# Local contexts multiplied in their bank, and norms, statistics and loads moved

## The edit

In the local attention the copy of the context bank is gone: VectorE multiplies CTX by the inverse sums straight from PSUM, one step after the slice's last products, before that step's mask. ScalarE makes logarithm and exponential one after the other, ahead of the step's score exponential (before, one stood ahead of it and one behind). All waits for the copy are now waits for the multiplication. The statistics of the layer norm after the local attention come 5 steps after their products and not 3, the norm step 2 later, the first transposes 1 later; one small job (`ln`, head pair 3, q) moves to the last step of the first part, and six tile loads are spread over six steps. In the opening, tiles 1 and 3 are normalised by VectorE, and ScalarE's first function is called on a constant before data is there. In the outer loop's heads 4 to 6 the order of the small jobs and output products changes.

```diff
@@ outer_jobs
-    gap = 1 if g < 4 else 2
     if g >= 4:
-        jobs = jobs[:4] + more[:2] + jobs[4:6] + more[2:4] + jobs[6:]
-        more = more[4:]
-    return (jobs + more[:1] + [("n", g + 1, "k"), ("n", g + 1, "q")] + more[1:1 + gap]
-            + [("mb", g + 1)] + more[1 + gap:])
+        return (jobs[:4] + more[:2] + jobs[4:6] + more[2:4] + jobs[6:7] + more[4:5] + jobs[7:]
+                + [("n", g + 1, "k"), more[5], ("n", g + 1, "q"), more[6], ("mb", g + 1), more[7]])
+    return (jobs + more[:1] + [("n", g + 1, "k"), ("n", g + 1, "q")] + more[1:2]
+            + [("mb", g + 1)] + more[2:])
@@ local_pieces
-    first = spread(heads(l), LAST_HEADS, 4.9, size, lambda j: 0)
+    first = spread(heads(l) + [("ln", l, 3, "q")], LAST_HEADS, 4.9, size,
+                   lambda j: LAST_HEADS - 1 if j == ("ln", l, 3, "q") else 0)
...
-        return NLU - 6 - LAST_HEADS
-    last = [("ln", l, 3, "q")] + output_tiles(l, 0) + output_tiles(l, 1) + slice_transposes(l, 0)
+        return NLU - 5 - LAST_HEADS
+    last = output_tiles(l, 0) + output_tiles(l, 1) + slice_transposes(l, 0)
@@ norm_step
-    return [m for m in range(NLU) if ("lwo", l, 3, 1) in LENDED[l][m]][0] + 4
+    return [m for m in range(NLU) if ("lwo", l, 3, 1) in LENDED[l][m]][0] + 6
@@ tensor: products_l (and the same in the waits for the banks elsewhere)
                     if r == 0 and m > 0:
-                        e.wait_ge(*cev_dve(l, m - 1))
-                        e.wait_ge(*dinv_act("log", l, m - 1))
+                        e.wait_ge(*ctx_dve(l, *UNITS[m - 1][0:2]))
@@ scalar: opening
-            e.wait_ge(*set_pool())
+            e.wait_ge(*set_pool("eps"))
+            e.activation(few[:, 0:1], eps[:, 0:1], AF.Ln)
+            e.wait_ge(*set_pool("edge"))
...
-                if t < NT:
+                if t < NT and t not in (1, 3):
@@ scalar: local attention
                     for k in ENDS:
                         if products_step(k) == m - 1:
-                            logs_l(l, k)
+                            inverse_l(l, k)
                     e.wait_ge(*score_pe(l, m))
...
                                  AF.Exp, bias=negL).then_inc(*exp_act.next(l, m))
-                    for k in ENDS:
-                        if products_step(k) == m - 1:
-                            powers((l, k), slice_number(k))
@@ vector: opening
+                if t in (0, 2):
+                    e.wait_ge(*root_act("a", t + 1))
+                    e.wait_ge(*stat_dve("a", t + 1))
+                    if t == 2:
+                        e.wait_ge(*tra_pe(1))
+                    e.tensor_scalar(xb[1], x_in8[t + 1], mv[:, 2 * t + 2:2 * t + 3],
+                                    rs[:, t + 1:t + 2], ALU.subtract, ALU.mult).then_inc(
+                        *norm_dve.next("a", t + 1))
+                elif t + 1 < NT:
                     minus_mean("a", t + 1)
@@ vector: local attention
                 for m in range(NLU + 4):
+                    for k in ENDS:
+                        if products_step(k) == m - 1:
+                            p, s = UNITS[k][0:2]
+                            e.wait_ge(*dinv_act(l, k))
+                            tt(ctxl(p, s * 512, 512), CTX, den_raw[slice_number(k) % 2],
+                               ALU.mult)._wait_ge(*ctx_pe(l, k)).then_inc(
+                                *ctx_dve.next(l, p, s))
                     if m < NLU:
                         mask(l, m)
-                    for k in ENDS:
-                        if products_step(k) == m - 2:
-                            p, s = UNITS[k][0:2]
-                            normalise_here((l, p, s), (l, k), ctxl(p, s * 512, 512),
-                                           slice_number(k))
                     for job in LENDED[l][m] if m < NLU else []:
                         lay(job)
...
-                    for k in ENDS:
-                        if products_step(k) == m:
-                            before = before_slice(k)
-                            evict_context((l, k), (l, k), (
-                                slice_number(k) % 2,
-                                ctx_dve(l, *UNITS[before][0:2]) if before is not None else None))
-                    for job in LENDED[l][m - 3] if m >= 3 else []:
+                    for job in LENDED[l][m - 5] if m >= 5 else []:
                         if job[0] == "lwo" and job[3] == 1:
                             shifted_stats(l, job[2])
@@ sync: local attention
-                    if m == LAST_HEADS + 1:
+                    if m == LAST_HEADS + 3:
                         e.wait_ge(*rope_dve("qk", ("lqk", l, 3, "q", 3)))
-                        for t in range(3, 9):
-                            load_n(t)
+                    if LAST_HEADS + 3 < m <= LAST_HEADS + 9:
+                        load_n(m - LAST_HEADS - 1)
```

More of the change, by code:

```diff
@@ L329, in local_pieces @@
 def local_pieces(l):
-    first = spread(heads(l), LAST_HEADS, 4.9, size, lambda j: 0)
+    first = spread(heads(l) + [("ln", l, 3, "q")], LAST_HEADS, 4.9, size,
+                   lambda j: LAST_HEADS - 1 if j == ("ln", l, 3, "q") else 0)
     def soonest(job):
-        if job[0] == "ln":
-            return 0
         if job[0] == "lwo":
             return products_step(end_of(3, job[2] // 4)) + 3 - LAST_HEADS
-        return NLU - 6 - LAST_HEADS
-    last = [("ln", l, 3, "q")] + output_tiles(l, 0) + output_tiles(l, 1) + slice_transposes(l, 0)
+        return NLU - 5 - LAST_HEADS
+    last = output_tiles(l, 0) + output_tiles(l, 1) + slice_transposes(l, 0)
     return first + spread(last, NLU - LAST_HEADS, 4.4, size, soonest)
@@ L656, in tile_ready, with normed_a @@
             return (hT_dve if t in DVE_TR else hT_act)("tr", t)
+        def normed_a(t):
+            return norm_dve("a", t) if t in (1, 3) else xb_act("a", t)
         def slice_ready(l, s):
@@ L677, in bank @@
                     elif cp == 0:
-                        e.wait_ge(*cev_dve(l, NLU - 1))
+                        e.wait_ge(*ctx_dve(l, 3, 3))
                     else:
@@ L798, in tensor @@
             for t in range(NT):
-                e.wait_ge(*xb_act("a", t))
+                e.wait_ge(*normed_a(t))
                 if t >= 2:
@@ L1446, in vector @@
             for t in range(NT + 2):
-                if t + 1 < NT:
+                if t in (0, 2):
[7 more added lines that the diff above has]
+                elif t + 1 < NT:
                     minus_mean("a", t + 1)
@@ L1801, in gpsimd @@
             e.memset(eps[:, 0:1], 1e-5)
-            e.memset(eps[:, 1:2], 1e-24)
-            e.memset(upper[:, :, 0:1], 0.0).then_inc(*set_pool.next())
+            e.memset(eps[:, 1:2], 1e-24).then_inc(*set_pool.next("eps"))
+            e.memset(upper[:, :, 0:1], 0.0).then_inc(*set_pool.next("edge"))
             e.wait_ge(*xin[1](1))
@@ L1941, in sync @@
                 if t >= 8:
-                    e.wait_ge(*xb_act("a", t - 8))
+                    e.wait_ge(*normed_a(t - 8))
                     e.wait_ge(*stat_dve("a", t - 8))
```

## What the kernel has to compute

```python
x = x + outer_attention(layernorm(x))          # 16 heads, head size 64, 3D rope, full softmax over 2048 keys
x = x + ffn(layernorm(x))                      # two layers of:
def layer(x):
    h = shift_token(x)                         # upper half of the features comes from the token before
    q, k, v = split(h @ wqkv)                  # 8 heads of 64
    q, k = rotary_xpos(l2norm(q) * qs, l2norm(k) * ks)
    x = x + local_attention(q, k, v) @ wo      # windows of 512, looks one window back
    h = layernorm(shift_token(x)) * lg + lb
    a, g = split(h @ w1 + b1)                  # 2 x 2730
    return x + (a * gelu(g)) @ w2 + b2
```

## Baseline

| | |
|---|---|
| time, median of 3 | 2147.69 us |
| the profiled execution's own time / its span | 2144.2 / 2142.7 us |
| TensorE matmuls busy | 2007.1 us (94%) |
| ScalarE, VectorE busy | 1123.6 us (52%), 936.4 us (44%) |
| TensorE idle in 780 to 960 us (local attention, first layer) | 32.2 us, granted clock 0.93, 0.87, 0.83 in 780-880, 880-920, 920-960 |
| TensorE idle in 1565 to 1655 us (the second layer's) | 23.3 us, granted clock 0.76 in 1565-1615, 0.91 in 1615-1655 |
| TensorE's waits in the opening for the normalised tiles (L803) | 22.5 us in 11 |
| ScalarE's first table load, after the first statistics | 1.28 us, at 6.37 us |

### One profiled run, no edit

The page is one execution under the profiler, slowest core; times in us unless marked ns, Lnnn a source line. Parts: engine busy times, 40 slices in busy tenths (PEclk is TensorE's granted clock), DMA queues, the critical chain, the costliest instruction groups (busy, mean ns, idle before and its releaser), DMA issues.

```text
span 2142.7 us, 33648 instructions; the slowest of 8 cores (2126.2 to 2142.7 us)
## 1 busy us (share of the span) xinstructions
PE 2007.1 (94%) x11264; PEld 786.6 (37%) x11264; DVE 936.4 (44%) x1939; ACT 1123.6 (52%) x1377; POOL 196.7 (9%) x213
## 2 busy tenths in 40 slices
PE   5899999999999899679999999999977999999999
PEld 3322222222223443234444444444322444444443
DVE  5645445455556668665221122115857522112211
ACT  6699999988989579664220112116976331001200
POOL 0000000000000002401111000230000111210111
PEclk9999999999999999889999999999979999999999
DMA  7511011333266424457765344231445677444423
GB/s 220 79 36 20 18 26 26 85 82 64 75 160 210 159 50 110 144 182 172 130 109 138 95 76 79 90 119 31 120 124 181 174 155 121 138 141 76 73 78 118
DMA packets 96405, 229.55 MB, mean 107 GB/s; under 512 B 34962, under 2 KB 35474, under 8 KB 95348
## 3 DMA queue, kind: packets, MB, share of 16 engines
q1 hardware_dynamic: 72916, 151.18, 22.2%
q0 software_dynamic: 22320, 74.46, 20.4%
q10 hardware_dynamic: 1008, 1.77, 0.3%
HBM read 242.62 MB, written 50.58 MB: 137 GB/s over the span
## 4 chain that ended last, share of the span: by engine, by line
PE 81%; DVE 5%; ACT 5%; issue 4%; DMA 3%; SPq 1%; DVEq 0%; ACTq 0%; POOLq 0%
PE P L988 15%; PE SP L963 13%; PE SP L969 13%; PE SP L864 7%; PE P L832 6%; PE P L698 6%; PE P L740 5%; PE P L850 3%; PE SP L747 2%; PE P L725 2%; PE P L759 2%; PE P L704 2%; ACT s_RG L1245 1%; PE SP L931 1%; PE P L907 1%
## 5 line engine op out<-in xcount | busy, mean ns | idle before, releaser
L1121 ACT ACTIVATE s_RG<-SP,s_few 128x1024 bf16<-128x1024 f32 x512 | 551.9, 1114 | 65.9 <-PE SP L864 30.3
L1276 ACT ACTIVATE s_RAW<-SP,s_b 128x512 bf16<-128x512 f32 x168 | 114.8, 687 | 495.8 <-PE SP L963 495.8
L1744 DVE SCALAR_TENSOR_TENSOR s_RG<-SP,s_b,s_RAW 128x512 bf16<-128x512 f32 (+1 forms) x176 | 131.5, 750 | 439.0 <-PE SP L969 411.8
L963 PE MATMUL SP<-s_R,s_RQ 128*128 128x512 bf16 x1344 | 317.4, 378 | 5.0 <-ACT s_R L1205 3.5
L969 PE MATMUL SP<-s_R,s_RQ 128*128 128x512 bf16 x1344 | 317.4, 378 | 0.0
L988 PE MATMUL P<-s_RV,s_RG 128*128 128x512 bf16 x1024 | 231.9, 379 | 6.8 <-DVE s_RG L1744 6.8
L1334 DVE TENSOR_TENSOR s_XT<-s_XT,P 128x512 f32<-128x512 f32 x136 | 92.7, 683 | 313.0 <-PE P L988 282.4
L864 PE MATMUL SP<-s_RQ 64*128 64x512 bf16 x1024 | 201.2, 389 | 6.7 <-ACT s_RG L1121 6.5
L963 PEld LDWEIGHTS SP<-s_R,s_RQ 128*128 128x128 bf16 x1344 | 130.0, 97 | 163.8 <-issue 6.9
L969 PEld LDWEIGHTS SP<-s_R,s_RQ 128*128 128x128 bf16 x1344 | 130.7, 97 | 159.4
L1245 ACT ACTIVATE s_RG<-SP,s_few 128x1024 bf16<-128x1024 f32 (+3 forms) x152 | 156.2, 1041 | 55.8 <-PE SP L931 55.6
(11 more groups left out here) (147 smaller groups left out, 2070.7 us busy)
## 6 DMA issues: line engine op xcount, KB each, us to landing
s_RQ<-w POOLq DMA_DIRECT2D x88, 512.0 KB, 5.3
s_XT<-xs SPq DMA_DIRECT2D x38, 512.0 KB, 3.7
xs<-s_XT SPq DMA_DIRECT2D x28, 512.0 KB, 2.8
s_RG<-x SPq DMA_DIRECT2D x16, 512.0 KB, 18.1
s_RG<-rns SPq DMA_DIRECT2D x32, 256.0 KB, 4.5
xs<-s_RT SPq DMA_DIRECT2D x16, 512.0 KB, 3.0
s_RV<-w POOLq DMA_DIRECT2D x32, 256.0 KB, 8.0
s_RX<-x1s SPq DMA_DIRECT2D x16, 512.0 KB, 4.4
```

What stands on the lines that cost most here:

```text
L963: ins = e.matmul(P[2 * (i % 2) + 1], w1_sb(ms * NU + u, 1, c), hT(c, lo, 512), start=c == 0, stop=c == 7)
L1121: e.activation(E_o[n % 4], SP2[n % 2], AF.Exp, bias=negB[:, g % 2:g % 2 + 1], scale=0.125).then_inc(*exp_act.next("o", n))
L1276: e.activation(gg[i % 2], P[2 * (i % 2) + 1], AF.Gelu, bias=b1[:, NU + u:NU + u + 1])._wait_ge(*w1_pe("g", l, i)).then_inc(*gelu_act.next( ...
L1744: e.scalar_tensor_tensor(gh(u, sl * 512, 512)[0:rows, :], P[2 * (i % 2)][0:rows, :], b1[0:rows, u:u + 1], gg[i % 2][0:rows, :], ALU.add, A ...
```

## Forecast, written ahead of the run

TensorE, busy 94% of the span, was taken as the bound, so only its idle time or clock counts. Terms 8.5 - 5 - 1.5 - 1.5 gave 0.5 us slower, about 2148 us, rounded to 2147 us, range 2137 to 2157 us.

## Measured

Slower: a run takes 0.74% more time than it did.

| | before | changed |
|---|---|---|
| time, median of 6 | 2149.89 us | 2161.52 us |
| ratio to before, 95% interval | | 1.0074, 1.0059 to 1.0088 |
| slowest core's span in the profiled execution | 2142.7 us | 2158.5 us |
| TensorE matmuls busy in it | 2007.1 us | 2006.1 us |
| VectorE, ScalarE busy | 936.4, 1123.6 us | 918.7, 1125.9 us |

The change costs 0.74%, some 16 us; the forecast was 2147 us, range 2137 to 2157 us. Ratios and single times here are those of executions in which no die ran longer at a lower clock, while the medians in the table are over all six, of which two of before were such slower ones, and so lie only 11.6 us apart.

The account below looks back on a forecast made before the run.

Parts of the forecast that it names:

- The chain of 1.9 us in place of 0.7 to 1.0 us: Local attention, eight boundaries without projection pieces: next products wait for logarithm, exponential and multiplication, start 0.95 us later; about 7.5 us lost.
- Elsewhere there is room: Other local attention boundaries: projection pieces leave enough room, 3.5 us against a chain of 1.9 us; 1 us added.
- VectorE's relief: Local attention: VectorE loses 16 copies of 0.68 us per layer, so output products wait less for additions; 5 us back.
- Statistics and norms two steps later: Local attention: their later place counted with the dropped copies as relief for VectorE, within the same 5 us.
- The opening: Kernel start: 1.28 us table load leaves the path, two of sixteen norms go to VectorE; input loads soon bind; 1.5 us saved.
- The outer loop: Outer loop: the reordered jobs save 1.5 us.

## Review

### Why the prediction was wrong

**The main cause.** Most of the time is lost because the local attention's context bank is set free later: with the multiplication in the bank alone, put into the kernel before, the kernel was 1.006 (1.0041 to 1.0079) times as long, against 1.0074 (1.0059 to 1.0088) with the whole change, and with the copy restored in the changed kernel it took 2143.69 and 2145.26 us, close to before. TensorE fills that bank, and the next slice may not start until it has been read. The reader was a copy of 0.68 us that ran beside ScalarE's logarithm. It became a multiplication that first needs logarithm (0.60 us) and exponential (0.63 us). With the multiplication alone the gaps between a slice's last sums and the next one's products grew from 91.9 to 112.5 us over both layers, and the two local attentions by 13.0 us. ScalarE's new order is part of that change and has a smaller share of its own, told below.

The prediction's sum came to 0.5 us slower (the 2147 us that it was rounded to lie 0.7 us under the 2147.69 us of before). Point by point:

- *The chain of 1.9 us in place of 0.7 to 1.0 us, at the eight boundaries of steps 38 to 54, 7.5 us.* Right in mechanism, and nearly in size: with the multiplication alone those gaps grew by 7.9 us, steps 37 to 55 took 8.3 us more over both layers, and one chain read row by row was 0.98 us longer. In the whole changed kernel those gaps grew by 11.0 us and the steps took 10.1 us more, 3 us of them by a place in VectorE's queue that had no term (the last point).
- *Elsewhere there is room, 1 us.* This is the step that failed. With the multiplication alone the other 22 gaps grew by 12.7 us; steps 0 to 37 took 3.0 us more and steps 65 to 75 4.7 us more (2.5 and 5.9 us in the changed kernel). Two readings of the trace before that it stood on were wrong. TensorE's 11 waits for the copy, 12.8 us, were said to mark the eight boundaries, but only seven of them stand there, with 4.9 us; the two after the slices of step 65 have 6.7 us, and two after those of step 70 1.3 us. And the boundary with 3.5 us of room that was to stand for the stretch with projection pieces is that of step 55, whose gap is filled by output products. After step 65 the copy itself stood behind statistics that had waited for a transfer, and the multiplication, one step further back in that queue, met more of them: the gap grew from 4.81 to 6.99 us in the first layer and from 4.14 to 6.54 us in the second. Between the slice of step 32 and the next there are but two pieces, in step 35, and between that of step 70 and the next none: the gaps after the slices of steps 32 and 70 were 1.24 to 1.77 us before, shorter than the new chain, and grew to 2.24 to 2.80 us. After step 8 the chain starts late, since ScalarE takes up the logarithm only 2.3 us after the sums (changed kernel, second layer); with the multiplication alone the gap grew from 3.60 to 4.54 us.
- *ScalarE's order.* It had no term. With the exponential of the sums ahead of the score exponential, and nothing else changed, the kernel was 1.002 (1.001 to 1.0031) times as long, about 4 us. By difference, some 9 of the 13 us of the multiplication are the wait for the bank; this split is worked out, not measured in one run.
- *VectorE's relief, 5 us back.* Mis-sized. The copies did go (936.4 to 918.7 us busy), but with the multiplication alone steps 55 to 65, where output products wait for additions, took only 2.4 us less over both layers, and 2.7 us less in the changed kernel. There the output products still waited 16.1 us for additions, 17.7 us before, so a busy VectorE was not what they mostly waited for.
- *Statistics and norms two steps later* were counted as relief only. In the changed kernel they shorten the gap of step 65 (3.73 against 6.99 us with the multiplication alone), but TensorE's transposes then wait 9.1 us for the lower norms, 1.9 us before. With statistics and norms put back where they had been, and nothing else, the changed kernel's ratio was 1.0065 (1.0045 to 1.0085), not to be told from 1.0074; with the copy put back and the norms left late, steps 65 to 75 took 5.4 us more than before. The multiplication alone costs 4.7 us there and both together 5.9 us, so the two costs do not add up. No relief came from this move.
- *The opening, 1.5 us.* Mis-sized. The first transpose came 1.36 us earlier, the fifth 0.16 us, and the outer attention's first score exponential 0.3 us, which a kernel with the old opening reached as early (83.7 us, against 83.9 us before and 83.6 us changed). By the seventh tile VectorE's statistics waited for the input transfer in both kernels, 4.8 us before and 3.9 us after.
- *The outer loop, 1.5 us.* Not found. The changed kernel reached the local attention 2.5 us late, and kernels with the old outer loop 1.8 and 2.3 us late in their own profiles. The part between the two local attentions took 2.7 us more and the part behind them 1.4 us more; no run explains these.
- *A change of places that had no term.* The scaling of the queries of head pair 3 had moved one step up in VectorE's queue and the context's reader one step down, so they changed places, and the reader waited out a transfer. With the scaling put behind the multiplication the gap fell from 6.40 to 3.20 us. The Trainium skill, "PSUM — Partial Sum Buffer", section "Engine vs sequencer instructions", says that the queues of ScalarE and VectorE are strict FIFO; the trace agrees, with a multiplication whose operands were complete at 1586.11 us and that started at 1590.16 us, behind an instruction that waited for a transfer.

The boundary after step 65 before the change, in the second layer, with the copy behind the statistics:

```profile
1628.86 0.69 DVE L1339 BATCH_NORM_STATS2 s_bst<-s_RT 128x6 f32<-128x512 f32 x1 [2.06 <-DMA s_RX<-s_RT]
...
1631.51 0.68 DVE L1419 COPY s_RX<-P 128x512 f32<-128x512 f32 x1
...
1632.44 0.41 PE L907 MATMUL P<-s_RG,s_RV 128*64 128x512 bf16 x2 [2.96 <-DVE s_RX L1419]
```

**The clock.** The granted clock fell clearly in the second layer only. Busy times of the engines in steps 37 to 75 of the second layer, in the slowest core of before, of the multiplication alone and of the changed kernel, in this order (start and end, length, TensorE, weight loads, VectorE, ScalarE, GpSimd, then the granted clock, DMA share, GB/s):

```profile
1568.00:1649.90 81.90, 62.37 (x412) 22.69 (x412) 50.38 (x108) 54.64 (x70) 0.13 (x1) 0.81 0.50 161
```

```profile
1573.60:1661.20 87.60, 62.81 (x412) 23.88 (x412) 45.67 (x99) 55.34 (x70) 0.83 (x2) 0.81 0.47 151
```

```profile
1574.20:1665.70 91.50, 62.67 (x408) 23.07 (x408) 46.00 (x101) 55.62 (x70) 0.87 (x2) 0.78 0.45 144
```

TensorE's idle time rose from 19.5 to 24.8 and 28.8 us. The granted clock, a mean over stretches at 2.4 and at 1.2 GHz, was 0.81, 0.81 and 0.78; as the median of the eight cores it was 0.85, 0.83 and 0.80 in these steps of the second layer and 0.85, 0.85 and 0.84 in the first. The Trainium skill, "TensorE: Matmul & The Clock Gate", section "HAM oscillation — how this bites in real kernels", tells of a kernel whose waits for transfers send TensorE back to the lower clock; the second layer agrees in direction, and the first shows no clear fall. TensorE's busy time for the same matmuls rose from 127.4 us in each local attention to 128.3 and 129.9 us in the changed kernel. By that estimate some 3 of the 15.0 us are matmuls at the lower level, and 12 us are idle time.

### What to carry to other kernels

Removing a copy out of a PSUM bank takes work off an engine and adds latency to the bank; where TensorE is the bound and waits for the bank, price the chain from the last matmul to the last read, not the engine's busy time. Do it at every boundary of the schedule, with its own gap: one roomy boundary says nothing about the ones at the edges of the stretches with filler work, and a sum of waits must be laid out by place before it is said to mark some of them. When an instruction moves in an in-order queue, list what now stands ahead of it, and what those wait for; a transfer that it has no use for can become its wait. Two costs at one place can hide each other, so take away each alone and both together before calling either free.

### What the runs showed of the hardware that was not expected

A VectorE multiplication of 128x512 that reads one f32 operand from a PSUM bank and one from SBUF and writes bf16 took 0.69 us (median of 32 in the profile of the multiplication alone). The plain copy out of the bank took 0.69 us and the multiplication of the copy 0.68 us (medians of 64 before), so the saving was one whole instruction per slice. The part of the kernel ahead of the local attention, with the same instructions, ended between 781.7 and 784.0 us in three profiled kernels, a spread of 2.3 us: a smaller term cannot be read from the difference of two such profiles.
